# A transformer layer kernel on eight cores: constant rows for seen compressed blocks, block work cut to a round's blocks, loads reordered

**Trace summary.** How to read it: one execution, slowest core, us unless ns; L and a number is a source line. 1 busy time by engine, 2 the same in 40 slices (tenths; PEclk the granted TensorE clock), 3 DMA queues, 4 the chain that set the end, 5 groups by cost and what they waited for, 6 DMA issues and landing times. The chain is left out here.

```text
span 833.1 us, 19417 instructions; the slowest of 8 cores (824.9 to 833.1 us)
## 1 busy us (share of the span) xinstructions
PE 637.3 (76%) x6432; PEld 358.7 (43%) x6432; DVE 477.3 (57%) x933; ACT 377.1 (45%) x712; POOL 158.5 (19%) x413
## 2 busy tenths in 40 slices
PE   2962534487679989999899998895634789998767
PEld 2532423354445645556444443452522354453246
DVE  3574843577767588866988772100272877773042
ACT  1232002263365455654666677765132046666611
POOL 0053001222334322332223212323000000000000
PEclk9985556887899999999999999998777789999979
DMA  7588448415252232520220100001902201100000
GB/s 175 128 164 189 104 72 155 118 24 85 36 81 45 30 63 37 89 35 3 46 35 7 30 2 4 2 2 16 173 1 83 62 13 37 53 2 2 1 0 26
DMA packets 54258, 46.45 MB, mean 56 GB/s; under 512 B 11919, under 2 KB 49431, under 8 KB 53523
## 3 DMA queue, kind: packets, MB, share of 16 engines
q1 hardware_dynamic: 54099, 45.18, 27.5%
q0 software_dynamic: 64, 0.03, 0.0%
HBM read 32.86 MB, written 5.77 MB: 46 GB/s over the span
## 5 line engine op out<-in xcount | busy, mean ns | idle before, releaser
L1195 ACT ACTIVATE A_probs<-A_psum 128x512 f32<-128x512 f32 x384 | 215.0, 598 | 151.9 <-PE A_psum L985 149.4
L1282 DVE TENSOR_REDUCE A_max<-A_psum 128x1 f32<-128x768 f32 (+6 forms) x172 | 175.7, 1043 | 46.8 <-PE A_psum L985 46.3
L985 PE MATMUL A_psum<-A_Q,A_K 114*128 114x512 bf16 x288 | 100.0, 387 | 10.8 <-ACT A_probs L1195 9.4
L985 PE MATMUL A_psum<-A_K,A_Q 112*128 112x512 bf16 (+3 forms) x384 | 96.2, 343 | 14.5 <-DVE A_max L1282 11.6
L2486 DVE TENSOR_REDUCE B_max<-B_psum 128x1 f32<-128x512 f32 x128 | 81.0, 684 | 22.6 <-PE B_psum L2334 21.8
L2468 ACT ACTIVATE B_probs<-B_psum 128x512 f32<-128x512 f32 x128 | 72.0, 596 | 43.8 <-PE B_psum L2334 43.3
L985 PE MATMUL A_psum<-A_probs,Vf 128*32 128x256 f32 (+1 forms) x1280 | 79.9, 367 | 2.8 <-ACT A_probs L1195 1.2
L1433 POOL TENSOR_SCALAR_AFFINE_SELECT A_probs<-A_probs 128x256 f32<-128x256 f32 (+1 forms) x96 | 47.6, 498 | 148.3 <-ACT A_probs L1195 125.8
L1269 DVE TENSOR_REDUCE A_max<-A_psum 128x8 f32<-128x1024 f32 x32 | 38.7, 1222 | 34.6 <-PE A_psum L985 33.8
L2334 PE MATMUL B_psum<-B_Kb,B_Q 128*128 128x512 bf16 (+3 forms) x128 | 45.9, 358 | 14.3 <-PEq L1979 11.0
L985 PEld LDWEIGHTS A_psum<-A_K,A_Q 112*128 112x128 bf16 x384 | 30.5, 101 | 51.7 <-issue 40.5
(11 more groups left out here) (293 smaller groups left out, 1002.7 us busy)
## 6 DMA issues: line engine op xcount, KB each, us to landing
A_Qc<-in_qc_rows SPq DMA_DIRECT2D x8, 512.0 KB
A_Q<-A_biasT SPq DMA_DIRECT2D x32, 128.0 KB, 4.7
qd<-p_split SPq DMA_DIRECT2D x8, 384.0 KB, 5.6
A_Q<-qd SPq DMA_DIRECT2D x16, 192.0 KB
B_Dk<-in_b_dk SPq DMA_DIRECT2D x8, 384.0 KB
A_Q<-qd SPq DMA_DIRECT2D x16, 128.0 KB
A_Qc<-qd SPq DMA_DIRECT2D x8, 192.0 KB
A_KW<-A_K SPq DMA_DIRECT2D x12, 120.0 KB, 4.8
```

The source lines that it names most:

```text
L985: return nc.tensor.matmul(out, stationary, moving, start=start, stop=True, skip_group_check=True)
L1195: nc.scalar.activation(probs[:, e % NP, :], src, ACT.Exp, scale=SCALE_A).then_inc(s_ar, 1)
L1282: op = nc.vector.reduce_max(dst, src, AX)
```

**Starting point.**

| | before |
|---|---|
| median time, us | 832.69 |
| three runs, us | 831.27 to 835.74 |
| span of the profiled core, us | 833.1 |
| spans of the eight cores, us | 824.9 to 833.1 |
| mean granted TensorE clock, by core | 0.872 to 0.901 |
| PE, PEld, DVE, ACT, POOL busy, us | 637.3, 358.7, 477.3, 377.1, 158.5 |
| DMA moved, MB | 46.45 |
| 80 to 120 us: PE, DVE, ACT busy, granted clock | 18.16, 26.71, 5.14 us, 0.54 |
| 120 to 160 us: PE, DVE, ACT busy, granted clock | 21.66, 18.97, 9.79 us, 0.65 |
| 300 to 350 us: PE, DVE, ACT busy, granted clock | 44.80, 40.79, 30.02 us, 0.97 |

**Computes.**

```python
# csim: query x 65 compressed blocks (one memory block and 64 blocks of 16 keys)
cmask = ck_last[None, :] < arange(n)[:, None]          # block seen only once it is complete
csim = where(cmask, csim, NEG);  c_out = softmax(csim) @ cv
imp = csim[..., 1:].mean(axis=2)                       # over the 4 heads of a group
imp = softmax(concat([-1000, imp]))[..., 1:]
sel_vals, sel_idx = top_k(imp, 8)                      # 8 blocks for each query, kept if > 1e-10
f_out = attention over the 8 chosen blocks and the query's own block (causal)
s_out = attention over a window of 64 keys back
out = gates[0]*c_out + gates[1]*f_out + gates[2]*s_out
```

**Patch.** Block rows of the compressed queries become constants: 17 rows, loaded once for each of the four buffers, with the position of a round put into four copies of `A_Kc`. Matmuls, maxima, importance, selection and bias rows run over `blocks_of(r)` = 16 (T + 1) blocks in place of 64 (fewer contraction rows in the fine maxima too; the rest of the rows in `A_Q` is cleared once). The bias is made by one VectorE operation, with no GpSimd step. Importance goes ahead of the compressed maxima. Queries of the later half, later weights, the second half of the keys and the raw ternary weights are loaded or written later.

```diff
+C_MAX, C_ALL = 65, 67
...
-        "Kc": m.sb("A_Kc", [P, UA, NBLK], BF16),
+        "Kc": m.sb("A_Kc", [P, QT // 2, UA, NBLK], BF16),
...
-    eng.dma_start(A["Kc"][R_BLK:R_ALL], bf("kc_rows").unsqueeze(1).broadcast_to([R_ALL - R_BLK, UA, NBLK])).then_inc(A["s_c"], 16)
+    eng.dma_start(A["Kc"][R_BLK:C_ALL].rearrange("r T u n -> r (T u n)"), bf("kc_rows")).then_inc(A["s_c"], 16)
+    seen_rows(eng, I, A["Qc"][0], A["s_c"])
...
-def load_seen(eng, I, A, r):
-    T, _ = round_of(r)
-    eng.dma_start(A["Qc"][r % NBC][R_BLK:R_MAX].rearrange("r u g t -> r (u g) t"),
-                  I["qc_rows"].bitcast(BF16)[:, SPAN * T:SPAN * T + SPAN].unsqueeze(1)
-                  .broadcast_to([NBLK, SLOTS * GA, SPAN])).then_inc(A["s_lc"][r % NBC], 16)
+def seen_rows(eng, I, Qc, sem):
+    eng.dma_start(Qc[R_BLK:C_MAX].rearrange("r u g t -> r (u g) t"), I["qc_rows"].bitcast(BF16).unsqueeze(1)
+                  .broadcast_to([C_MAX - R_BLK, SLOTS * GA, SPAN])).then_inc(sem, 16)
...
                 attention_constants(sp, I, A)
-                load_seen(sp, I, A, 0)
+                sp.wait_ge(s_cls, 2)
+                for hp in range(2):
+                    sp.dma_start(A["Vc"][NBLK * hp:NBLK * hp + 1, hp, :, 0:DA],
...
-                write_queries(0)
+                sp.wait_ge(pool.sem, pool.at(0, "rl0"))
+                write_queries(sp, S, A, 0)
                 sp.wait_ge(A["s_kd"], 32)
                 load_keys(sp, S, A, 0)
                 sp.wait_ge(A["s_qd"][0], 32)
                 load_compressed(sp, S, A, 0)
                 load_queries(sp, S, A, 0, 0)
                 load_queries(sp, S, A, 0, 1)
-                write_queries(1)
+                sp.wait_ge(pool.sem, pool.at(0, "rl1"))
+                write_queries(sp, S, A, 1)
                 sp.wait_ge(dve.sem, dve.at(0, "cklo"))
                 for row, part in enumerate(K_PARTS):
-                    sp.dma_start(A["Kc"][DA * row:DA * row + DA], cks[:, part]).then_inc(A["s_cmp"], 16)
-                write_queries(2)
-                write_queries(3)
+                    sp.dma_start(A["Kc"][DA * row:DA * row + DA].rearrange("r T u n -> r T (u n)"),
+                                 cks[:, part].rearrange("p h n -> p (h n)").unsqueeze(1)
+                                 .broadcast_to([DA, QT // 2, COLS])).then_inc(A["s_cmp"], 16)
                 sp.wait_ge(s_vs, 32)
-                sp.wait_ge(A["s_cmp"], 16 * 6)
-                sp.wait_ge(A["s_vc"], 16 * 2)
-                sp.wait_ge(A["s_qd"][1], 32)
...
-SEL_STEPS = (["mem", "imax", "chi", "clo", "esum", "thr"] + [f"top{t}" for t in range(8)] + ["above", "kept", "sought"]
+SEL_STEPS = (["mem", "imax", "esum", "thr"] + [f"top{t}" for t in range(8)] + ["chi", "clo", "above", "kept", "sought"]
...
+def blocks_of(r):
+    return SPAN // BLK * (r // 2 + 1)
...
-    comps = [(1.25, "comp", w, 0), (1.25, "comp", w, 1), (1.5, "imp", w, 0)] if w < ROUNDS else []
+    cost = 0.2 + blocks_of(w) / 64
+    comps = [(cost, "imp", w, 0), (cost, "comp", w, 0), (cost, "comp", w, 1)] if w < ROUNDS else []
     fine = [(0.15 + n * ng * P * (t + 1) / 960.0, "fine", v, i)
             for i, (u, t, g, ng, n) in enumerate(fine_items(v // 2))] if v < ROUNDS else []
+    half = len(fine) // 2
     if r <= 0:
-        return wins[:2] + comps + wins[2:] + fine
...
-    first = [(1.25, "comp", 0, 0), (1.25, "comp", 0, 1), (1.5, "imp", 0, 0)]
+    first = [(1, "imp", 0, 0), (1, "comp", 0, 0), (1, "comp", 0, 1)]
...
-    second = [(1.25, "comp", 1, 0), (1.25, "comp", 1, 1), (1.5, "imp", 1, 0)] + fine
+    second = [(1, "imp", 1, 0), (1, "comp", 1, 0), (1, "comp", 1, 1)] + fine
...
-        lo = STEP_AT[SLOTS * r] - (AHEAD if r else 0)
+        lo = STEP_AT[SLOTS * r] - (AHEAD if r else -1.5)
...
+                    nb = blocks_of(r)
                     for u in (2 * half, 2 * half + 1):
-                        sp.dma_start(Q[r % NBQ][R_BLK:R_MAX, 0, u], biasT[:, u].unsqueeze(1)
-                                     .broadcast_to([NBLK, GA, SPAN])).then_inc(s_b[half], 16)
+                        sp.dma_start(Q[r % NBQ][R_BLK:R_BLK + nb, 0, u], biasT[0:nb, u].unsqueeze(1)
+                                     .broadcast_to([nb, GA, SPAN])).then_inc(s_b[half], 16)
...
-                load_seen(sp, I, A, 1)
+                seen_rows(sp, I, Qc[1], s_sr[1])
+                sp.wait_ge(A["s_qd"][1], 32)
                 load_compressed(sp, S, A, 1)
                 bias_rows(0, 0)
                 bias_rows(0, 1)
                 comp_max_rows(0)
+                load_queries(sp, S, A, 1, 0)
+                load_queries(sp, S, A, 1, 1)
                 window_rows(sp, I, Q[1], s_wr)
-                load_queries(sp, S, A, 1, 0)
                 max_rows(0)
                 window_key_rows(1)
                 load_window_keys(sp, A, 1)
-                load_queries(sp, S, A, 1, 1)
+                for i in (2, 3):
+                    write_queries(sp, S, A, i)
+                sp.wait_ge(s_zr, 1)
                 bias_rows(1, 0)
                 bias_rows(1, 1)
                 comp_max_rows(1)
-                load_seen(sp, I, A, 2)
+                seen_rows(sp, I, Qc[2], s_sr[2])
                 load_compressed(sp, S, A, 2)
                 window_key_rows(2)
-                sp.wait_ge(A["s_qd"][2], 32)
-                sp.wait_ge(A["s_qd"][3], 32)
-                load_keys(sp, S, A, 1)
...
-                        load_seen(sp, I, A, r + 3)
+                        if r == 0:
+                            seen_rows(sp, I, Qc[3], s_sr[3])
+                        if r == 1:
+                            sp.wait_ge(A["s_qd"][2], 32)
+                            sp.wait_ge(A["s_qd"][3], 32)
                         load_compressed(sp, S, A, r + 3)
-                    if r == 0:
+                    if r == 1:
                         ternary.load(sp, I)
-                        load_weights(sp, G, I)
+                        load_weights(sp, G, I, 0)
+                        load_keys(sp, S, A, 1)
+                    if r == 3:
+                        load_weights(sp, G, I, 1)
...
-                    if c == 0:
-                        te.wait_ge(A["s_lc"][r % NBC], 16 * C_LOADS * (r // NBC + 1))
                     out = into_dve(("comp", r, c))
-                    _, u0 = round_of(r)
+                    (T, u0), nb = round_of(r), blocks_of(r)
                     for u in (2 * c, 2 * c + 1):
                         for g in range(GA):
                             for t in range(2):
                                 col = ((u % 2 * GA + g) * 2 + t) * NBLK
-                                last = add(out[:, col:col + NBLK], Qc[r % NBC][0:R_MAX, u, g, P * t:P * t + P],
-                                           Kc[0:R_MAX, u0 + u, :], col % GRP == 0)
+                                last = add(out[:, col:col + nb], Qc[r % NBC][0:C_MAX, u, g, P * t:P * t + P],
+                                           Kc[0:C_MAX, T, u0 + u, 0:nb], col % GRP == 0)
...
+                    rows_ = R_BLK + blocks_of(r)
                     if n > GRP:
-                        q = Q[p][0:R_MAX, 0, u, g0, col:col + P]
-                        add(out[:, 0:GRP], q, K[0:R_MAX, u0 + u, 0:GRP], True)
-                        add(out[:, GRP:n], q, K[0:R_MAX, u0 + u, GRP:n], True)
+                        q = Q[p][0:rows_, 0, u, g0, col:col + P]
...
+                    if n == 0 and g == 1:
+                        te.wait_ge(A["s_vc"], 16 * 2)
+                        te.wait_ge(A["s_vm"], 16 * 2)
...
                         op = nc.vector.reduce_max(mxc[:, 2 * i:2 * i + 2].rearrange("p u g t -> p (u g t)"),
-                                                  src.rearrange("p (x n) -> p x n", n=NBLK), AX)
+                                                  src.rearrange("p (x n) -> p x n", n=NBLK)[:, :, 0:blocks_of(r)], AX)
...
                     e = ("imp", w, 0)
                     ve.wait_ge(s_df, d_at[e])
-                    rows_ = dve_slot(e)[:, 0:GRP].rearrange("p (t n) -> p t n", t=8)
-                    nc.vector.memset(rows_[:, :, nb], -1000.0 * GA / SCALE_A).then_inc(sel.sem, 1)
+                    nb = blocks_of(w)
+                    rows_ = dve_slot(e)[:, 0:GRP].rearrange("p (t n) -> p t n", t=8)[:, :, 0:nb]
+                    nc.vector.memset(rows_[:, :, 0], -1000.0 * GA / SCALE_A).then_inc(sel.sem, 1)
                     ve.wait_ge(sel.sem, sel.at(w, "mem"))
                     nc.vector.reduce_max(imax[:], rows_, AX).then_inc(sel.sem, 1)
                     ve.wait_ge(sel.sem, sel.at(w, "imax"))
-                    nc.vector.tensor_tensor(imp[:], rows_, imax[:].unsqueeze(2).broadcast_to([P, 8, NBLK]),
+                    nc.vector.tensor_tensor(imp[:, :, 0:nb], rows_, imax[:].unsqueeze(2).broadcast_to([P, 8, nb]),
...
-                        op = nc.vector.max(out=top[:, t, :], in_=imp[:, t, 0:nb])
+                        op = nc.vector.max(out=top[:, t, :], in_=imp[:, t, 1:nb])
...
```

(94 more changed lines are left out.)

55 lines of the change are left out of this document (25 added, 30 removed).

**Predicted.** Up to round 1 no engine was taken as full: serial VectorE selections, a GpSimd hand-over and load waits bound it; later VectorE and TensorE are nearly busy. 832.7 - 25 - 4 + 20 gives about 824 us, between 808 and 842.

**Outcome.** The edit cost 1.7% of the run time.

| | before | after |
|---|---|---|
| median time of four runs, us | 833.08 | 847.44 |
| range, us | 831.27 to 835.74 | 846.67 to 849.75 |
| ratio, 95% interval | | 1.0174 (1.014 to 1.0209) |
| span of the profiled core, us | 833.1 | 845.6 |
| granted TensorE clock, by core | 0.872 to 0.901 | 0.865 to 0.880 |

A forecast was written before the change was run, and what follows sets the result against it.

The forecast's parts named there:

- The main cause of the loss: Start of round 1: ScalarE stalls about 25 us for the raw ternary weights, landing near 208 us; 20 us charged.
- the first term of the sum: Up to round 1: 25 us saved by shorter selections and by waits for loads that hide or mostly go.
- Shorter selections: Before round 1: importance first and no GpSimd step save 8 us before the first bias, 4 us more off the second selection.
- the wait of 10.70 us for compressed queries: Before round 1: mostly goes, as 512 KB of seen rows becomes 136 KB; deferred query writes take some back.
- The wait of 6.30 us for window keys: Before round 1: can hide behind scores, which now start before the second round's maxima.
- The deferred query writes: Before round 1: they take back some of the gain; in the slower case they hold back the second round's bias rows.
- The late saving: Behind round 1: 4 us saved by shorter VectorE work.
- The strongest way to the other side: Whole kernel: 25 us stall stays, start saves only 15 us, late saving nil, ending at 843 us.
- The chance given to a slowdown: Whole kernel: slower by over 0.5%, chance 0.25, against 0.60 for faster and 0.15 for within 0.5%.

**Why the prediction failed.**

The prediction was 824 us (808 to 842); the time was 847.4, slower and not faster than the 833.1 of the kernel before. The main cause of the slowdown is one move: the load of the raw ternary weights, put into SyncE's second pass over the rounds, costs 18 to 21 us. The prediction had that; what it had wrong is the gain set against it.

**The main cause of the loss was foreseen, and its size nearly so.** The prediction said that the raw ternary weights, moved into SyncE's second pass, would be asked for long before they land, would stop ScalarE for about 25 us, and cost 20 us. In the changed kernel ScalarE waited 19.14 us in one piece for them, and TensorE 18.6 us for ScalarE; the weights landed 9.6 us behind their issue, and not the 14.0 that the prediction had taken over from the kernel before. With this load alone put back, the changed kernel took 829.3 us in place of 847.4 (18.1 us less; 20.6 by the ratios to the kernel before, timed beside each). With this load alone moved in the kernel before, that kernel went from 836.1 to 856.0 us (19.9 us more, with a wait of 25.11 us). That later waits would absorb some of the stall holds there, where 5 of the 25 us did not reach the end; in the changed kernel 1 us of the 19 at most did not. So this one move made the slowdown: without it the change would have been a gain of 0.7%.

**The step that failed is the first term of the sum, 25 us saved up to round 1.** The measured gain at the point where ScalarE comes to the ternary weights was 3.4 us on the profiled core (182.01 us before, 178.59 after, by the score ahead of it), and 0.7 us by the medians of the eight cores (179.8 and 179.1). The parts of it:

- Shorter selections: right in kind. A compressed maximum over 256 elements took 0.41 us against 1.22 over 1024; the bias took 0.69 us on VectorE where a 0.43 us VectorE step and a 1.25 us GpSimd step stood. The first bias was ready 3.6 us earlier (86.86 against 90.48), though TensorE began 3.3 us later, so the selection itself was about 7 us shorter against 8 forecast. Up to the second bias another 5.7 us were won against 4 forecast, so that it was ready 9.3 us earlier (105.27 against 114.56). What was lost again was lost behind it, in waits for loads.
- Loads: wrong. The prediction said that the wait of 10.70 us for compressed queries would mostly go, as 512 KB of constant rows became 136 KB: it took fewer bytes for a cheaper load. It was the dearer one. At the rates seen, 136 KB at 20 to 24 GB/s are about 6 us, and 512 KB at the 191 GB/s of the kernel before under 3 (estimates). A DMA with 17 rows ran on one DMA engine of 16 (share 0.07, 20 to 24 GB/s), four times ahead of or inside the first two rounds, and what stood behind it in SyncE's queue waited: one constant load took 9.96 us to issue (1.15 before), three loads of compressed queries 12.01 us (4.57 before). TensorE entered the rounds at 78.26 us, not 74.95, and the wait for compressed queries stayed at 9.87 us (10.70 before). The wait of 6.30 us for window keys, forecast to hide, was still 3.02 us. With the ternary load back and the 17 rows cut in 16 and 1, same bytes, these waits of the queue fell to 0.66 and 1.52 us and the kernel took 817.9 us in place of 829.3, 11.4 us by the medians (6.5 by the ratios, whose intervals overlap). Over the eight cores ScalarE came to the ternary weights at 162.2 to 168.2 us with the rows cut, and at 173.8 to 180.0 without. Cutting a load of 19 rows too gave 814.1 us, and its ratio to the kernel before (0.9765, 0.9729 to 0.9802) lies clear of that without the cuts (0.9927, 0.9899 to 0.9955).
- The size: too large even without this. With both loads cut ScalarE came to the ternary weights at 163.2 us by the median, 16.6 us ahead of the kernel before, and not 25. Which part of the sum was too large is not shown.
- The deferred query writes, which the prediction named as the danger, were not the cause. Put back ahead of the rounds (ternary load early) they made the kernel 3.6 us slower: TensorE then began 2.1 us later by the medians of the cores, and on the profiled core it waited 12.46 us for the second round's compressed queries. This was measured with the one-engine loads still in place; without them it was not tried.
- The six broadcast loads of the compressed keys, four times their size before, were not it either: with a quarter of their bytes (ternary load early) they took 7.2 us to issue by the median of the cores against 8.0, TensorE began 0.6 us earlier, and the time did not fall (833.6 against 829.3 us). That run also made SyncE wait for these loads, which held the window keys back by 2.3 us; whether this is why it was longer stays open.

The Trainium skill has this rule: in "DMA: Bandwidth & Descriptors", section "Why a DMA increments its semaphore by 16 and not by 1", a DMA issued from SyncE runs on the largest number of engines up to 16 that divides the slowest dimension (other than 1) of both sides, with 127 partitions on one engine as an example. By that rule 17 and 19 rows get one engine, 16 rows and the 64 rows of before 16; the measured shares of 0.07 for 17 rows, and the issue times with 16 and 1, agree. The prediction counted bytes and not rows.

**The late saving was right.** 4 us were forecast behind round 1 for shorter VectorE work. In the changed kernel the lag of 15.8 us behind the stall had shrunk to 10.8 us at the last round's maxima, but later waits may have taken up some of the stall there. The run with only the ternary load put back has no stall: by the medians of its eight cores it was 1.1 us ahead of the kernel before where ScalarE comes to the ternary weights, and 5.9 us ahead at the last round's maxima (497.8 against 503.6 us), so 4.8 us were won behind round 1.

**The strongest way to the other side** in the prediction, 843 us, took the whole stall of 25 us, only 15 us won at the start because of the deferred writes, and no late saving. It had the right shape and the wrong agent for the start, and its size was still 4 us short. The chance given to a slowdown, 0.25, was too low: the sum set a stall worked out from two engines' timelines against a gain that hung on loads whose shape nobody had costed.

**What to carry to other kernels.**

When a load moves, find on every engine the entry that asks for its data, and set the new issue time plus landing against it; here an engine that asked early stopped the engines behind it, and at most 5 us of a wait of 25, and 1 us of one of 19, came back later. When a load is made smaller, look at its slowest dimension before its bytes: here 17 rows (20 to 24 GB/s) were slower than 64 rows with four times the bytes (a stretch at 191 GB/s), and two DMAs of 16 and 1 rows cost 0.96 us to issue and freed the queue. Look for stretches where the mean DMA share is 0.06 to 0.07 while the queue has work: one engine of 16 is 0.0625.

**What the runs showed of the hardware.**

- A DMA of 136 KB in 17 rows of 512-byte pieces ran at 20 to 24 GB/s with a DMA share of 0.07, and cut in 16 and 1 rows the same stretch showed 183 GB/s at 0.87.
- Such a DMA holds the issuing queue, not only its own data: the load issued next, of other data into another tile, took 9.96 us to issue where it took 1.15 us before the change and 0.66 us with the rows cut. A long issue time in the queue's timeline was thus a sign of what stood ahead, more than of a load's own size; six loads of 8 KB took 4.96 to 12.52 us on the eight cores.
- Small matmuls with fewer moving columns were shorter: 48 with 16 columns took 1.43 us (30 ns each), 32 with 64 columns 1.87 us (58 ns each), both at a granted clock of 0.50 (1.2 GHz). They also had 65 and 112 contraction rows, so the two are not told apart.
